# Causal attention: a ring of key blocks, chunks of all head groups from long to short, and a new pacing of the row maxima

**Profiler page.** The page is one execution under the profiler, slowest core; times in us unless marked ns, Lnnn a source line. Parts: engine busy times, 40 slices in busy tenths (PEclk is TensorE's granted clock), DMA queues, the critical chain, the costliest instruction groups (busy, mean ns, idle before and its releaser), DMA issues. The chain is left out here.

```text
span 4420.3 us, 89199 instructions
## 1 busy us (share of the span) xinstructions
PE 4226.0 (96%) x34414; PEld 2216.0 (50%) x34414; DVE 3279.3 (74%) x6854; ACT 2635.1 (60%) x3058; POOL 470.8 (11%) x352
## 2 busy tenths in 40 slices
PE   6799999999999999589999999999999979999999
PEld 4643333333333334454333333333333578888887
DVE  6799999999999981679999999999997042222233
ACT  2227777777777776223777777777777533333322
POOL 4500000000000000440000000000000013333332
PEclk8859999999999999776999999999999979999999
DMA  4541121122111001540011100100000110000001
GB/s 152 139 71 25 36 47 21 30 51 40 35 30 24 16 15 36 181 116 15 22 24 29 23 20 22 31 20 20 19 16 13 45 27 13 11 11 14 15 29 43
DMA packets 113936, 170.87 MB, mean 39 GB/s; under 512 B 17713, under 2 KB 53425, under 8 KB 113586
## 3 DMA queue, kind: packets, MB, share of 16 engines
q1 hardware_dynamic: 113586, 166.02, 15.6%
HBM read 125.06 MB, written 39.85 MB: 37 GB/s over the span
## 5 line engine op out<-in xcount | busy, mean ns | idle before, releaser
L719 ACT ACTIVATE att_prob<-att_sT 128x1024 f32<-128x1024 f32 (+3 forms) x2304 | 2198.1, 954 | 840.6 <-PE att_sT L819 421.7
L745 DVE TENSOR_REDUCE att_part_max<-att_s_max 128x1 f32<-128x512 f32 x3584 | 2200.5, 686 | 54.9 <-PE att_s_max L804 44.4
L804 PE MATMUL att_s_max<-att_K,att_Q 48*128 48x512 f32 (+3 forms) x4608 | 1712.1, 452 | 45.8 <-DMA att_K<-k_dram 29.9
L819 PE MATMUL att_sT<-att_Q,att_K 50*128 50x512 f32 (+3 forms) x4608 | 1647.0, 432 | 0.0
L840 PE MATMUL att_o_acc<-att_prob,tok_b 128*17 128x256 f32 (+1 forms) x17408 | 1341.0, 380 | 1.1 <-ACT att_prob L719 1.1
L804 PEld LDWEIGHTS att_s_max<-att_K,att_Q 48*128 48x128 f32 x4608 | 735.5, 192 | 936.8 <-DVE att_part_max L745 608.7
L819 PEld LDWEIGHTS att_sT<-att_Q,att_K 50*128 50x128 f32 x4608 | 694.3, 186 | 122.3 <-issue 105.8
L840 PEld LDWEIGHTS att_o_acc<-att_prob,tok_b 128*17 128x17 f32 x17408 | 289.1, 95 | 684.5 <-issue 334.9
L1225 DVE TENSOR_TENSOR moe_h<-moe_gated,moe_ps 128x512 f32<-128x512 f32 x192 | 132.2, 689 | 571.8 <-ACT moe_gated L1188 570.9
L742 DVE CUSTOM_DVE_ANT_0 att_masked_s<-att_s_max,mask_q 128x128 f32<-128x128 f32 (+3 forms) x1024 | 448.3, 487 | 89.2 <-PE att_s_max L804 70.5
L1188 ACT ACTIVATE moe_gated<-moe_ps 128x512 f32<-128x512 f32 x192 | 115.0, 599 | 396.1 <-PE moe_ps L1256 396.1
(11 more groups left out here) (134 smaller groups left out, 2824.5 us busy)
## 6 DMA issues: line engine op xcount, KB each, us to landing
att_Q<-q_dram SPq DMA_DIRECT2D x384, 128.0 KB, 3.9
att_K<-k_dram SPq DMA_DIRECT2D x192, 128.0 KB, 4.2
q_dram<-qkv_parts SPq DMA_DIRECT2D x32, 512.0 KB, 3.2
k_dram<-qkv_parts SPq DMA_DIRECT2D x16, 512.0 KB, 2.8
moe_raw<-w_all SPq DMA_DIRECT2D x24, 288.0 KB, 2.8
att_K<-k_dram SPq DMA_DIRECT2D x192, 32.0 KB, 1.8
qkv_xb<-x SPq DMA_DIRECT2D x8, 512.0 KB, 4.0
qkv_cos<-rope SPq DMA_DIRECT2D x8, 512.0 KB, 4.5
```

Source lines behind the costliest of these rows:

```text
L719: nc.scalar.activation(prob[:, u % 2, 2 * p:2 * p + 2, off:CHUNK], sT[p][:, :, off:CHUNK], ACT.Exp, scale=DH ** -0.5).then_inc(exp_done, 1)
L745: nc.vector.reduce_max(part_max[:, n % 2, h, j, b:b + 1], bank[i % BANKS][:, 0:w], AX.X).then_inc(item_taken, 1)
L804: nc.tensor.matmul(out[:, 0:w], Q[MAX_ROWS, n % QSLOTS, h, j * P:(j + 1) * P], K[MAX_ROWS, slot, kh(h), 0:w], start=True, stop=True).then_ ...
L819: mm = nc.tensor.matmul(sT[p][:, h % 2, off:CHUNK], K[SCORE_ROWS, slot, kh(h), at:at + P], Q[SCORE_ROWS, n % QSLOTS, h, off:CHUNK], start= ...
```

**Timings so far.**

| | before |
|---|---|
| median of 3 runs | 4422.0 us (4418.78 to 4428.41) |
| profiled execution, time | 4422.09 us |
| profiled execution, span | 4420.3 us |
| PE busy | 4226.0 us (96%) |
| DVE busy | 3279.3 us (74%) |
| ACT busy | 2635.1 us (60%) |
| q1 (the loads and stores) | 166.02 MB, 15.6% of 16 engines |

**Task.**

```python
scores = jnp.einsum('bhqd,bhkd->bhqk', Qr, Kr) * DH ** (-0.5)
scores = jnp.where(causal[None, None], neg, scores)
pattern = jax.nn.softmax(scores, axis=-1)
heads = jnp.einsum('bhqk,bhkd->bhqd', pattern, Vh)
```

**Modification.** Chunks of all groups now go together: chunks 7 and 0 of each group, then 6 and 1 of each, then 5 of each, and so on down to 2 of each. Keys are no longer held by group: each chunk's blocks are loaded for it, in the order of use, into a ring of 8 slots, and a slot's next load starts when its last tile (for the half of the maxima) or its last unit (for the half of the scores) has gone. The pacing is new: the points (unit work done before chunk n, tile work needed by then) get an upper convex hull, and after each unit the maxima stand at the hull; the last point asks for all maxima four units ahead of the last chunk.

```diff
-        KSLOTS = NCH + 1
+        KSLOTS = NCH
-        SLOWEST = 0.8
-        alternate = [c for big in range(NCH // 2) for c in (NCH - 1 - big, big)]
-        orders = [alternate[::-1] if g % 2 else alternate for g in range(NGROUPS - 1)] + [range(NCH - 1, -1, -1)]
-        chunks = [(g, c) for g in range(NGROUPS) for c in orders[g]]
+        together = [(NCH - 1, 0), (NCH - 2, 1)] + [(c,) for c in range(NCH - 3, 1, -1)]
+        chunks = [(g, c) for some in together for g in range(NGROUPS) for c in some]
...
+        k_blocks = [(n, s) for n, (_, c) in enumerate(chunks) for s in range(c, -1, -1)]
+        k_at = {block: m for m, block in enumerate(k_blocks)}
...
-            pace = spent[-1] / sum(unit_cost(*unit) for unit in units)
-            by = [spent[min(len(tiles), ends[n] + ROWS_LEAD)] for n, _ in units] + [spent[-1]]
-            for u in range(len(units) - 1, -1, -1):
-                by[u] = max(by[u], by[u + 1] - pace * unit_cost(*units[u]))
+            done = [0]
+            for unit in units:
+                done.append(done[-1] + unit_cost(*unit))
+            settled = unit0[len(chunks) - 1] - GROUP
+            needs = [(done[unit0[n]], spent[min(len(tiles), ends[n] + ROWS_LEAD)]) for n in range(len(chunks) - 1)] + [(done[settled], spent[-1])]
+            hull = []
+            for x, y in needs:
+                while len(hull) > 1 and (hull[-1][1] - hull[-2][1]) * (x - hull[-1][0]) <= (y - hull[-1][1]) * (hull[-1][0] - hull[-2][0]):
+                    hull.pop()
+                hull.append((x, y))
+            def goal(u):
+                for (x0, y0), (x1, y1) in zip(hull, hull[1:]):
+                    if done[u] <= x1:
+                        return y0 + (y1 - y0) * (done[u] - x0) / (x1 - x0)
+                return spent[-1]
...
             for u, (n, b) in enumerate(units):
-                until, goal = at, max(by[u + 1], spent[at] + SLOWEST * pace * unit_cost(n, b))
-                while until < ends[min(n + QSLOTS, len(chunks) - 1)] and spent[until] < goal:
+                until = at
+                while until < ends[min(n + QSLOTS, len(chunks) - 1)] and spent[until] < goal(u + 1):
                     until += 1
...
-                    def load_k(at, arrived, g, b):
+                    def load_k(at, arrived, m):
+                        n, b = k_blocks[m]
+                        g = chunks[n][0]
                         for r, part in zip(at, K_PART):
                             src = k_dram[part].rearrange("(h d) t -> d h t", d=DH)[:, g * KH:(g + 1) * KH, b * CHUNK:(b + 1) * CHUNK]
-                            sp.dma_start(K[r:r + DH, k_slot(g, b), :, :].bitcast(F32), src).then_inc(arrived[k_slot(g, b)], 16)
+                            sp.dma_start(K[r:r + DH, m % KSLOTS, :, :].bitcast(F32), src).then_inc(arrived[m % KSLOTS], 16)
...
-                            if i == last_max_k[g, b] and next_k(g, b) is not None:
+                            m = k_at[n, b]
+                            if i == last_max_k[m] and m + KSLOTS < len(k_blocks):
                                 sp.wait_ge(item_ready, i + 1)
-                                load_k(MAX_AT, k_max_in, *next_k(g, b))
+                                load_k(MAX_AT, k_max_in, m + KSLOTS)
...
-                            if u == last_score_k[g, kb // TPC] and next_k(g, kb // TPC) is not None:
+                            u, m = unit0[n] + b, k_at[n, key_blocks[n][b][0] // TPC]
+                            if u == last_score_k[m] and m + KSLOTS < len(k_blocks):
                                 sp.wait_ge(scores_ready, PAIRS * (u + 1))
-                                load_k(SCORE_AT, k_score_in, *next_k(g, kb // TPC))
+                                load_k(SCORE_AT, k_score_in, m + KSLOTS)
```

More of the change, by code:

```diff
@@ L531, in attention @@
         ROWS_LEAD = 4 * GROUP
-        SLOWEST = 0.8
-        alternate = [c for big in range(NCH // 2) for c in (NCH - 1 - big, big)]
-        orders = [alternate[::-1] if g % 2 else alternate for g in range(NGROUPS - 1)] + [range(NCH - 1, -1, -1)]
-        chunks = [(g, c) for g in range(NGROUPS) for c in orders[g]]
+        together = [(NCH - 1, 0), (NCH - 2, 1)] + [(c,) for c in range(NCH - 3, 1, -1)]
+        chunks = [(g, c) for some in together for g in range(NGROUPS) for c in some]
+        assert sorted(chunks) == [(g, c) for g in range(NGROUPS) for c in range(NCH)]
         key_blocks = [[(TPC * c + TPC - 1 - b, (TPC - 1 - b) * P) for b in range(TPC)] + [(kb, 0) for kb in range(TPC * c - 1, -1, -1)]
@@ L540, in attention @@
         unit0 = [sum(len(b) for b in key_blocks[:n]) for n in range(len(chunks) + 1)]
-        def k_slot(g, s):
-            return s if s or g % 2 == 0 else NCH
+        k_blocks = [(n, s) for n, (_, c) in enumerate(chunks) for s in range(c, -1, -1)]
+        k_at = {block: m for m, block in enumerate(k_blocks)}
         def kh(h):
@@ L569, in steps_in_order @@
             ends = [sum(len(t) for t in max_tiles[:n + 1]) for n in range(len(chunks))]
-            pace = spent[-1] / sum(unit_cost(*unit) for unit in units)
-            by = [spent[min(len(tiles), ends[n] + ROWS_LEAD)] for n, _ in units] + [spent[-1]]
-            for u in range(len(units) - 1, -1, -1):
-                by[u] = max(by[u], by[u + 1] - pace * unit_cost(*units[u]))
+            done = [0]
[13 more added lines that the diff above has]
+                return spent[-1]
             steps, at = [], 0
-            while at < len(tiles) and spent[at] < by[0]:
+            while at < len(tiles) and spent[at] < hull[0][1]:
                 steps.append(Step(tiles[at:at + 2 * GROUP], None))
@@ L578, in steps_in_order @@
             for u, (n, b) in enumerate(units):
-                until, goal = at, max(by[u + 1], spent[at] + SLOWEST * pace * unit_cost(n, b))
-                while until < ends[min(n + QSLOTS, len(chunks) - 1)] and spent[until] < goal:
+                until = at
+                while until < ends[min(n + QSLOTS, len(chunks) - 1)] and spent[until] < goal(u + 1):
                     until += 1
-                assert spent[until] >= by[u + 1]
+                assert spent[until] >= min(goal(u + 1), spent[-1])
                 steps.append(Step(tiles[at:until], (n, b)))
@@ L619, in attention @@
             for i, n, s, j, h in step.tiles:
-                last_max_k[chunks[n][0], s] = last_max_q[n] = i
+                last_max_k[k_at[n, s]] = last_max_q[n] = i
         last_score_k = {}
@@ L623, in attention @@
             for b, (kb, off) in enumerate(key_blocks[n]):
-                last_score_k[g, kb // TPC] = unit0[n] + b
+                last_score_k[k_at[n, kb // TPC]] = unit0[n] + b
         with Space(name) as s:
@@ L671, in place_rows @@
                             sp.dma_start(dst.bitcast(F32), rows_sb[:, part, :].bitcast(F32)).then_inc(rows_in, 16)
[L673 to L677, removed]
                     for half, k_arrived, q_arrived in ((MAX_AT, k_max_in, q_max_in), (SCORE_AT, k_score_in, q_score_in)):
                         load_q(half, q_arrived, 0)
-                        for b in range(NCH - 1, -1, -1):
-                            load_k(half, k_arrived, 0, b)
+                        for m in range(KSLOTS):
+                            load_k(half, k_arrived, m)
                         for n in range(1, QSLOTS):
                             load_q(half, q_arrived, n)
-                    load_k(MAX_AT, k_max_in, 1, 0)
-                    load_k(SCORE_AT, k_score_in, 1, 0)
                     for step in steps:
                         for i, n, b, j, h in step.tiles:
-                            g = chunks[n][0]
-                            if i == last_max_k[g, b] and next_k(g, b) is not None:
+                            m = k_at[n, b]
+                            if i == last_max_k[m] and m + KSLOTS < len(k_blocks):
                                 sp.wait_ge(item_ready, i + 1)
-                                load_k(MAX_AT, k_max_in, *next_k(g, b))
+                                load_k(MAX_AT, k_max_in, m + KSLOTS)
                             if i == last_max_q[n] and n + QSLOTS < len(chunks):
@@ L699, in _ @@
                             n, b = step.unit
-                            g, kb, u = chunks[n][0], key_blocks[n][b][0], unit0[n] + b
-                            if u == last_score_k[g, kb // TPC] and next_k(g, kb // TPC) is not None:
+                            u, m = unit0[n] + b, k_at[n, key_blocks[n][b][0] // TPC]
+                            if u == last_score_k[m] and m + KSLOTS < len(k_blocks):
                                 sp.wait_ge(scores_ready, PAIRS * (u + 1))
-                                load_k(SCORE_AT, k_score_in, *next_k(g, kb // TPC))
+                                load_k(SCORE_AT, k_score_in, m + KSLOTS)
                             if b == len(key_blocks[n]) - 1 and n + QSLOTS < len(chunks):
@@ L797, in max_tile @@
                     def max_tile(i, n, b, j, h):
```

(12 more changed lines are left out.)

**Predicted.** The prediction took VectorE's row maxima to bound the attention; shorter tails would save 53 and 65 us, 118 us in all, less some 15 us for later rows and uneven steps, giving 4320 us, range 4275 to 4375.

**After the run.** Slower: a run takes 3.9% more time than it did.

The changed kernel takes 4593.57 us, median of 4 runs (4561.03 to 4620.96), against 4420.39 us (4417.16 to 4428.41): a ratio of 1.0386, 95% interval 1.03 to 1.0472. It is 173 us slower. The profiled execution took 4616.2 us with a span of 4614.4 us, so it is one of the slower two of the four; their times also scatter far more than those of the kernel before, and the four mean clocks of TensorE go with them (0.927 at 4561.03, 0.924 at 4570.95, 0.914 at 4616.2, 0.913 at 4620.96 us; before 0.951).

What follows compares the result with a forecast made beforehand.

Steps and rivals of the forecast that it cites:

- VectorE's maxima bound the attention: Middle of the first attention: VectorE's row maxima set the pace, 95% busy, four taking 2.46 us against 1.9 to 2.0 for exponentials.
- A tail of 16 units instead of 40 saves 118 us: End of each attention, after the last maximum: fewer units left there save 53 and 65 us, 118 us in all.
- 113 MB of key loads are hidden: Key loads, 144 per attention instead of 32: 81 GB/s over 1400 us, which eight blocks of lead should hide.
- Idle time at chunk borders stays: VectorE at chunk borders: its idle 5% was expected to stay, since there are as many chunks.
- The rival, late shifts, at 4625 us: Chunk starts: shifts wait behind key loads, 5 us at each of 64 chunks, giving 4625 us; chance of slower 0.08.

**Why the prediction was wrong.**

I forecast 4320 us, 100 us faster; it is 173 us slower. The main cause of the measured outcome is the new pacing, and most of it through TensorE's granted clock. With the old pacing put back on the new order and the ring, the kernel takes 4443.65 us, 25 us above the kernel before. The time at half clock (1.2 instead of 2.4 GHz) rose from 389 to 740 us in the profiled executions, and a unit that takes 2.44 us at full clock takes 4.27 us at half: 351 us times 0.43 make 150 of the 194 us between the two spans. Counted unit by unit instead, the units at a clock under 0.97 took 190 us over 2.44 us each in the two attentions, 14 us in the kernel before; these 176 us hold whatever else slowed the same units.

- *"VectorE's maxima bound the attention"*: this is the step that failed. VectorE was 95% busy because the static list gave it four tiles (one row maximum of 128 queries by 512 keys each) of 0.61 us per unit of 2.44 us (the scores, exponentials and values of 128 keys), not because it held the units up. TensorE's scores and values of a unit take 0.66 and 0.56 us per half, twice, which is 2.43 us without any maximum. The rows that I had showed it: 247 instructions of ScalarE in 300 us with VectorE 95% busy, 34 in 40 us with VectorE nearly idle, that is 0.82 and 0.85 per us. If the maxima had been the bound, the units would have sped up once they were gone. At four tiles the two engines are about even; only with more than four does a step get longer (2.88 us with five, 3.12 with seven, in the kernel before).
- *"A tail of 16 units instead of 40 saves 118 us"*: the tail, in which no maxima are left, did fall, from 86 to 38 us, and was worth nothing. In the tail a unit takes 2.43 us, and with four maxima beside it 2.44; a unit taken out of the tail costs as much in the middle. The sum had also taken the tails too long: they held 36 units, and in the second attention the maxima end at 3408.7 us, which leaves 87 us and not 100. With a longer lead and wider matmuls for the maxima (4509.71 us in all), the first attention kept a whole clock after its lead and the short tail, and took 1468 us from first to last exponential, against 1447 before.
- *"113 MB of key loads are hidden"*: right where shifts have steps to spare. With these loads alone put into the kernel before, it took 4423.8 us, a ratio of 1.0011 (1.0001 to 1.0021). They do slow the shifts behind them in the queue (median 4.0 us to land instead of 1.8), which counts once the lead is short. The 113 MB are the first attention's; the second, with loads of 32 KB instead of 128 KB, moves 28 MB.
- *"Idle time at chunk borders stays"*: wrong, and here the clock comes in. Maxima that stand only as far ahead as needed bring the next chunk's short diagonal tiles beside a chunk's short first units, and let the shifts, which the scores need, arrive last. TensorE then either idles (2.99, 3.21 and 3.01 us at three chunks of the first attention) or runs thin between waits of 0.2 to 0.4 us for VectorE, and the clock halves for up to 41 us. Matmuls widened to 512 columns left the stretches behind the three waits and took away nearly all others (half clock 740 to 483 us, time 4561.21 us), and a lead of 32 tiles instead of 16 took away those three and, in the first attention, nearly all of the rest (half clock 472 us, time 4521.76 us).
- *The rival, late shifts, at 4625 us*: its time was near, its mechanism was a part. I priced it at 5 us at each of 64 chunks; waits over 0.9 us came at four chunks, 13 us in all with the very first. The price is the clock behind them, which I had not counted. That its time came near is luck.

On the clock, the Trainium skill, page "TensorE: Matmul & The Clock Gate", section "A second HAM failure mode: psum-queue depth-cycling", says that small idle times of TensorE between groups of matmuls can be enough to make its clock go back and forth between the two levels. The trace agrees: the fall at 676 us has no wait longer than 0.3 us ahead of it, in the rows of the matmuls.

What stays open: by the first estimate 44 us of the profiled 194 are not clock. The waits for shifts are 13 of them. Part of the rest lies in steps into which short tiles crowd, five or more to a unit (2.9 to 3.4 us each at full clock, where a plain step takes 2.44). An attention of the kernel before has 44 of these steps, of the changed kernel 55, of the runs with the longer lead 56. With the longer lead and wide maxima, in the first attention, they took 41 us over 2.44 us each, 25 us in the kernel before: 16 of the 21 us that stayed lost there. No run took them alone away. Nor is it shown what at these places takes the clock down: in the second attention of that same kernel it fell three times, with no wait over 0.15 us ahead. The order of chunks and the pacing also cost more together (173 us) than the pacing alone (67 us) and the order with the ring (25 us) add up to. By the step lists, 24 of 32 chunks then have 8 steps or fewer from last maximum to first unit, 12 with the pacing alone and 4 with the order and the ring under the old pacing, and late shifts came only where a short lead and the ring's loads met; that these are the reasons was not tried by itself.

**What to carry to other kernels.**

Before a tail is shortened, compare the rate of the work in the tail with its rate in the middle: where they are the same, the engine that left early was not the bound, however busy it was, and moving its work wins nothing. A schedule that holds a lead to what is just needed gives away the slack that hid late DMAs and short instructions; here, with TensorE as the bound, a few thin microseconds were followed by up to 41 us at half clock, so the granted clock by narrow windows belongs among the first things read in a slower run.

**What the runs showed that I had not expected.**

After a fall, the clock stayed at half while TensorE was busy in every microsecond of the record: 20.00 of 20 us from 392 to 412 us, at a granted clock of 0.50, behind one wait of 3 us; and 32.00 of 32 us from 684 to 716 us. (The ends of matmuls are modelled, so busy does not tell how full the engine was.) So a short cause was followed by a loss of 10 to 18 us (24 and 41 us times 0.43). The kernel also became uneven by it: its four runs span 60 us, and the slower ones are those with the lower mean clock, while the kernel before spans 11 us.
